# Axial attention: four heads of scores in one contraction, probabilities as the standing operand, and the copies of a unit divided anew

### What is the reference?

```python
B, H, W, C = 16, 56, 56, 64;  NH, KD, FF = 8, 8, 256
def masa(x):
    q, k, v = x @ q_w + q_b, (x @ k_w + k_b) * KD ** -0.5, x @ v_w + v_b
    lepe = dwconv5x5(v)
    # heads: (b, h, w, NH, KD)
    attn_w = softmax(einsum('bhqnd,bhknd->bhnqk', qh, kh) + mask_w)
    vw     = einsum('bhnqk,bhknd->bhnqd', attn_w, vh)
    attn_h = softmax(einsum('bqwnd,bkwnd->bwnqk', qh, kh) + mask_h)
    out    = einsum('bwnqk,bknwd->bqwnd', attn_h, vw)
    return (out + lepe) @ out_w + out_b
x = x + dwconv3x3(x)
x = x + masa(layernorm(x))
return x + gelu(layernorm(x) @ fc1_w + fc1_b) @ fc2_w + fc2_b
```

### What was edited?

Heads are kept in their natural order (the weights are no longer interleaved). The transposed scores use keys laid out for four heads in 128 rows (each head's 8 channels four times: high, high, low, low) against queries (high, low, high, low); a matmul covers four heads, 224 columns. The products are taken with the probabilities standing and the values moving; they come out upright, in two banks that alternate by chunk. The copies of their turned form and the transposes are gone. The projections alternate between two banks. The copies that spread queries and keys are made anew: eight copies of 32 rows build the query layout and eight of 32 rows put it in place (64 and 16 rows before), eight of 32 rows build the keys' (four of 64 before), and GpSimd's queue issues five of the eight copies for the maxima scores (two before), all those that place queries (four of eight before) and the keys' (none before), in two consecutive chunks.

```diff
-            def view(t):
-                return t[0:n, at:at + C].rearrange("p (d s) -> p d s", d=KD)
-            a = src[0:n, 0:C].rearrange("p (s d) -> p d s", d=KD)
+            def view(t):
+                return t[0:n, at:at + C]
+            a = src[0:n, 0:C]
...
-        pvt_ps = al.ps("pvt_ps", [128, 2, 256], F32)
-        pv_ps = al.ps("pv_ps", [128, 8 * 128], F32)
-        pj = [al.ps("pj", [128, 512], F32)[:, :], pv_ps[:, 512:1024]]
+        pv_ps = [al.ps(f"pv_ps{u}", [128, 512], F32) for u in range(2)]
+        pj = [al.ps(f"pj{u}", [128, 512], F32)[:, :] for u in range(2)]
...
-        K_SP, K_POOL = range(0, 6), range(6, NH)
-        Q_SP, Q_POOL = range(0, 4), range(4, NH)
+        K_SP, K_POOL = range(0, 3), range(3, NH)
...
-            return pj[which if i.rows and i.at == 0 else 0]
+            return pj[which]
...
+        def every_fourth(t, first, e):
+            return bass.AP(tensor=t[:, :, :].tensor, offset=(2 * first + e) * UW, ap=[[8 * UW, 32], [1, UW]])
...
-        def fill_q(eng, i, w, heads, s_in):
-            wait(eng, hq_in[w], unit_count(i, 32))
+        def fill_q(eng, i, w):
+            wait(eng, q4_in[w], unit_count(i, 128))
             wait(eng, st_done, cnt(i, 2 * w + 1, 7, 7 - 28))
-            for s in heads:
-                eng.dma_start(head_rows(qx[w], QX_ROW[w], s, 2 * KD, s * UW),
-                              head_rows(q_hilo[w], UW, s, 2 * KD, 0)).then_inc(s_in[w], 16)
+            for s in range(NH):
+                rows = slice(32 * (s % 4), 32 * (s % 4) + 32)
+                eng.dma_start(qx[w][rows, s, :], q4[w][rows, s // 4, :]).then_inc(qx_in_sw[w], 16)
+
+        def fill_k4(eng, i, w, e):
+            wait(eng, qk_low, cnt(i, 2 * w + 1, 2, 2))
+            wait(eng, st_done, cnt(i, 2 * w + 1, 7, 7 - 28))
+            rows = slice(C + 32 * e, C + 32 * e + 32)
+            for y, part in enumerate((qk_hi[w], qk_hi[w], qk_lo[w], qk_lo[w])):
+                eng.dma_start(every_fourth(k4[w], y, e), part[rows, :]).then_inc(k4_in_sw[w], 16)
...
-                sp.dma_start(q_hilo[w][0:C, :], qk_hi[w][0:C, :]).then_inc(hq_in[w], 16)
-                sp.dma_start(q_hilo[w][C:2 * C, :], qk_lo[w][0:C, :]).then_inc(hq_in[w], 16)
-
-            def keys_twice(i, w):
...
-                for y in range(2):
-                    sp.dma_start(k_hi2[w][C * y:C * y + C, :], qk_hi[w][C:2 * C, :]).then_inc(k2_in[w], 16)
-                    sp.dma_start(k_lo2[w][C * y:C * y + C, :], qk_lo[w][C:2 * C, :]).then_inc(k2_in[w], 16)
+                for e in range(2):
+                    for y, part in enumerate((qk_hi[w], qk_lo[w], qk_hi[w], qk_lo[w])):
+                        sp.dma_start(every_fourth(q4[w], y, e), part[32 * e:32 * e + 32, :]).then_inc(q4_in[w], 16)
...
-                if v % 2 == 0:
-                    if is_there(*n4):
-                        keys_and_units(n4[0], w)
-                        queries(n4[0], w)
+                if v % 2 == 0 and is_there(*n4):
+                    keys_and_units(n4[0], w)
+                if v % 2 and is_there(*n3):
+                    queries(n3[0], w)
...
                 if v % 2 == 0 and is_there(*n2):
-                    fill_q(pool, n2[0], 1 - w, Q_POOL, qx_in_sw)
-                if v % 2 == 0 and is_there(*n4):
-                    fill_k(pool, n4[0], w, K_POOL, kx_in_sw)
+                    fill_q(pool, n2[0], 1 - w)
+                    fill_k4(pool, n2[0], 1 - w, 0)
+                if v % 2 and is_there(*n1):
+                    fill_k4(pool, n1[0], 1 - w, 1)
+                if v % 2 and is_there(*n3):
+                    fill_k(pool, n3[0], w, K_POOL, kx_in_sw)
...
-                for n, k in enumerate((k_hi2[w], k_lo2[w])):
+                for e in range(2):
+                    four = slice(4 * e, 4 * e + 4)
                     for r in range(2):
                         ln = line_of(v, r, j)
-                        ins = pe.matmul(out[64 * r:64 * r + L].rearrange("p (s q) -> p s q", q=L),
-                                        k[:, L * ln:L * ln + L], q[:, :, ln, :], start=False, stop=n == 1)
+                        ins = pe.matmul(out[64 * r:64 * r + L].rearrange("p (s q) -> p s q", q=L)[:, four, :],
+                                        k4[w][:, e, L * ln:L * ln + L], q[:, four, ln, :], start=False, stop=e == 1)
...
-                    for h in range(2):
-                        for a in range(4):
+                    for a in range(4):
+                        for h in range(2):
                             at = VW * j + 36 * a + 18 * h
-                            ins = pe.matmul(pvt_ps[32 * a:32 * a + 18, n % 2, 64 * h:64 * h + L], vx[v][:, at:at + 18],
-                                            prob[n % 4][:, 4 * h + a, :], start=True, stop=True)
+                            ins = pe.matmul(pv_ps[v % 2][64 * h:64 * h + L, 18 * (4 * j + a):18 * (4 * j + a) + 18],
+                                            prob[n % 4][:, 4 * h + a, :], vx[v][:, at:at + 18], start=True, stop=True)
...
-            def turn_products(i, v):
...
-            def take_products(g):
...
             def normalise(i, v):
...
-                wait(dve, sel_done, cnt(i, v, 1, 1))
-                got = pv_ps[0:120, 0:PAIRS * 128].rearrange("p (n k) -> p n k", k=32)[:, :, 0:18]
+                wait(dve, pv_done, groups(pair(i, v, PAIRS)))
+                got = pv_ps[u][0:120, 0:PAIRS * 72].rearrange("p (n k) -> p n k", k=18)
```

More of the change, by code:

```diff
@@ L30 @@
 PW = VW // 2
-PVT = 10
 KXW = NH * UW
@@ L93, in __init__ @@
         self.q_unit1 = self.inputs[:, KXW:KXW + UW]
+        self.prob2 = self.inputs[:, KXW + UW:KXW + UW + 2 * S8].bitcast(F32).rearrange("p (s q) -> p s q", q=L)
         self.band_row, self.input_row = band, 4 * pixels
@@ L578, in attention_phase @@
         sb, sem = al.sb, al.sem
-        k_hi2 = [sb(f"k_hi2{w}", [128, UW], BF16) for w in range(2)]
-        k_lo2 = [sb(f"k_lo2{w}", [128, UW], BF16) for w in range(2)]
+        k4 = [sb(f"k4{w}", [128, 2, UW], BF16) for w in range(2)]
         q_unit = [setup.q_unit0[:, :], setup.shared.q_unit1]
@@ L583, in attention_phase @@
         qk_lo = [sb(f"qk_lo{w}", [128, UW], BF16) for w in range(2)]
-        q_hilo = [sb(f"q_hilo{w}", [128, UW], BF16) for w in range(2)]
+        q4 = [sb(f"q4{w}", [128, 2, UW], BF16) for w in range(2)]
         kx, mvt = setup.shared.kx, setup.shared.mvt
         qx = [setup.shared.qx0, sb("qx1", [128, NH, UW], BF16)[:, :, :]]
-        KX_ROW = [setup.shared.band_row, setup.shared.input_row]
-        QX_ROW = [setup.shared.band_row, KXW]
         mneg = [sb(f"mneg{u}", [64, 2, L], BF16) for u in range(2)]
@@ L592, in attention_phase @@
         mm = [sb(f"mm{u}", [128, PAIRS * NH], BF16) for u in range(2)]
-        prob = [sb(f"prob{t}", [128, NH, L], F32) for t in range(3)] + [setup.mask_f[0]]
-        pvt = sb("pvt", [128, PVT, 2, 64], F32)
+        prob = [sb(f"prob{t}", [128, NH, L], F32) for t in range(2)] + [setup.shared.prob2, setup.mask_f[0]]
         rec = [sb(f"rec{u}", [128, PAIRS * NH], F32) for u in range(2)]
@@ L609, in attention_phase @@
         kmask_in, kmask_put = setup.kmask_in, [sem(f"kmask_put{w}") for w in range(2)]
-        pvt_clear = sem("pvt_clear")
+        pv_clear = sem("pv_clear")
         mvt_set = [sem(f"mvt_set{u}") for u in range(2)]
@@ L615, in attention_phase @@
         kx_in_sw = [sem(f"kx_in_sw{w}") for w in range(2)]
-        qx_in = [sem(f"qx_in{w}") for w in range(2)]
         qx_in_sw = [sem(f"qx_in_sw{w}") for w in range(2)]
         qu_in = [sem(f"qu_in{w}") for w in range(2)]
-        hq_in = [sem(f"hq_in{w}") for w in range(2)]
-        k2_in = [sem(f"k2_in{w}") for w in range(2)]
+        q4_in = [sem(f"q4_in{w}") for w in range(2)]
+        k4_in_sw = [sem(f"k4_in_sw{w}") for w in range(2)]
         mx_first = sem("mx_first")
@@ L731, in attention_phase @@
         VALUES_AT = {1: 0, 4: 1}
-        TURN_AT = 2
         NORMALISE_AT = 3
@@ L753, in fill_k @@
             for s in heads:
-                eng.dma_start(head_rows(kx[w], KX_ROW[w], s, KD, s * UW), head_rows(qk_hi[w], UW, C + s, KD, 0)).then_inc(s_in[w], 16)
-        def fill_q(eng, i, w, heads, s_in):
-            wait(eng, hq_in[w], unit_count(i, 32))
+                eng.dma_start(kx[w][KD * s:KD * s + KD, s, :], qk_hi[w][C + KD * s:C + KD * s + KD, :]).then_inc(s_in[w], 16)
+        def fill_q(eng, i, w):
+            wait(eng, q4_in[w], unit_count(i, 128))
             wait(eng, st_done, cnt(i, 2 * w + 1, 7, 7 - 28))
-            for s in heads:
-                eng.dma_start(head_rows(qx[w], QX_ROW[w], s, 2 * KD, s * UW),
-                              head_rows(q_hilo[w], UW, s, 2 * KD, 0)).then_inc(s_in[w], 16)
+            for s in range(NH):
[7 more added lines that the diff above has]
+                eng.dma_start(every_fourth(k4[w], y, e), part[rows, :]).then_inc(k4_in_sw[w], 16)
         def mask_k(eng, n, s):
@@ L838, in queries @@
                 wait(sp, qk_low, cnt(i, 2 * w + 1, 2, 2))
```

(75 more changed lines are left out.)

14 lines of the change are left out of this document (removed).

### Where does the old version spend its time?

One profiled execution on the slowest core, in us unless ns is written; L12 is line 12 of the kernel. 1 busy time (PEld: TensorE's weight loads), 2 busy tenths in 40 slices (PEclk: granted clock), 3 DMA queues, 4 the chain that ended last, 5 costly groups with the idle time before them and its releaser, 6 DMA issues. The chain is left out here.

```text
span 376.6 us, 13022 instructions; the slowest of 8 cores (373.5 to 376.6 us)
## 1 busy us (share of the span) xinstructions
PE 286.9 (76%) x5318; PEld 188.9 (50%) x5318; DVE 251.8 (67%) x470; ACT 246.0 (65%) x466; POOL 168.0 (45%) x229
## 2 busy tenths in 40 slices
PE   2966601557589899888889999999669785777994
PEld 2766601421346555354544555555457775445663
DVE  4949978686546667776886566561269596688721
ACT  5992845488367678875667667666469725367871
POOL 8589888373032321313203141311064991259960
PEclk9998655555689999999999999999955696669999
DMA  3962076305677667756645675631149618001112
GB/s 80 182 137 45 5 158 146 91 21 140 139 154 154 140 128 135 154 108 152 130 106 121 126 161 122 144 58 25 23 100 183 125 30 147 4 0 26 45 44 66
DMA packets 82579, 38.16 MB, mean 101 GB/s; under 512 B 74072, under 2 KB 76440, under 8 KB 82520
## 3 DMA queue, kind: packets, MB, share of 16 engines
q1 hardware_dynamic: 79348, 35.02, 44.9%
q0 software_dynamic: 2496, 2.20, 2.3%
q10 hardware_dynamic: 676, 0.11, 0.2%
HBM read 9.08 MB, written 8.03 MB: 45 GB/s over the span
## 5 line engine op out<-in xcount | busy, mean ns | idle before, releaser
L1238 DVE TENSOR_REDUCE att_mm<-att_s_ps 128x8 bf16<-128x448 f32 x112 | 68.8, 622 | 39.5 <-PE att_s_ps L989 36.1
L1132 ACT ACTIVATE att_prob<-att_st_ps 128x448 f32<-128x448 f32 x84 | 45.1, 542 | 24.9 <-PE att_st_ps L1023 23.8
L782 POOL DMA_DIRECT2D band_lo<-att_mneg x16 | 8.3, 524 | 77.6 <-ACT att_mneg L1120 70.1
L1038 PEld LDWEIGHTS att_pvt_ps<-att_prob,set_vx 128*18 128x18 f32 x1344 | 18.7, 98 | 26.7 <-ACT set_mask_f L1132 10.1
L1038 PE MATMUL att_pvt_ps<-att_prob,set_vx 128*18 128x56 f32 x1344 | 27.7, 216 | 4.9 <-ACT set_mask_f L1132 2.7
L1114 ACT ACTIVATE att_qk_hi<-att_pj,set_bias 128x392 bf16<-128x392 f32 x28 | 16.4, 586 | 20.8 <-PE att_pj L940 20.5
L1219 DVE SCALAR_TENSOR_TENSOR att_qk_lo<-att_pj,set_bias,att_qk_hi 128x392 bf16<-128x392 f32 x28 | 17.4, 622 | 15.7 <-ACT att_qk_hi L1114 15.6
L1146 ACT ACTIVATE set_vx<-att_vf 56x224 f32<-56x224 f32 x64 | 25.8, 404 | 1.2
L940 PE MATMUL att_pj<-xn,set_w 128*64 128x392 bf16 x112 | 17.7, 397 | 11.2 <-DVE att_qk_lo L1219 6.4
L989 PE MATMUL att_s_ps<-band_hi,set_q_unit 120*56 120x448 bf16 x112 | 23.1, 413 | 4.1 <-DVE att_mm L1238 2.2
L989 PE MATMUL att_s_ps<-inputs 120*56 120x448 bf16 x112 | 21.2, 367 | 2.4 <-issue 2.3
(11 more groups left out here) (240 smaller groups left out, 860.9 us busy)
## 6 DMA issues: line engine op xcount, KB each, us to landing
att_k_hi<-att_qk_hi SPq DMA_DIRECT2D x16, 196.0 KB, 3.5
att_k_lo<-att_qk_lo SPq DMA_DIRECT2D x16, 196.0 KB, 4.2
pos_total<-inputs SPq DMA_DIRECT2D x4, 448.0 KB, 7.2
inputs<-in_x SPq DMA_DIRECT2D x16, 105.0 KB, 3.9
inputs<-v_scratch SPq DMA_DIRECT2D x16, 105.0 KB, 3.5
x_scratch<-pos_total SPq DMA_DIRECT2D x16, 98.0 KB
att_q_hilo<-att_qk_hi SPq DMA_DIRECT2D x8, 196.0 KB, 3.2
att_q_hilo<-att_qk_lo SPq DMA_DIRECT2D x8, 196.0 KB, 3.7
```

The source lines that it names most:

```text
L1038: ins = pe.matmul(pvt_ps[32 * a:32 * a + 18, n % 2, 64 * h:64 * h + L], vx[v][:, at:at + 18], prob[n % 4][:, 4 * h + a, :], start=True, st ...
L1132: act.activation(out, src, ACT.Exp).then_inc(exp_done, 1)
L1238: dve.tensor_reduce(mm[v % 2][:, NH * j:NH * j + NH], s_ps[j % 2][:, 0:S8].rearrange("p (s k) -> p s k", k=L), AX.X, ALU.max).then_inc(max ...
```

### How long did it take before?

| what | value |
|---|---|
| time, median of 3 runs | 378.91 us (378.21 to 379.51) |
| the profiled execution | 378.46 us, span of its slowest core 376.6 us |
| busy of the span | PE 76%, DVE 67%, ACT 65%, POOL 45% |
| mean granted TensorE clock | 0.855 to 0.865 of full speed |
| ACT copies of the turned products (L1154) | 56, 19.9 us in all |
| ACT exponentials (L1132, one of two groups) | 542 ns each |
| DVE row maxima (L1238) | 622 ns each |

### What did the forecast say?

TensorE was taken to set attention's pace: 16 x 1.6 = 25 us less, with 3 us taken back by products and 3 to 4 by first-unit copies, net about 18 us: 361 us, 8 times in 10 between 351 and 371.

### What happened to the run time?

New time over old: 1.024, so slower.

The changed kernel takes 387.98 us (median; 384.68 to 388.42) against 378.56 us beside it: ratio 1.024, 95% interval 1.017 to 1.031, so 2.4% slower. 361 us had been forecast. In some executions of a kernel the cores of one die run longer at a lower clock; the ratios here leave these out, so that they can differ a little from the quotient of two medians.

The account below looks back on a forecast made before the run.

Parts of the forecast that it names:

- the sum: Attention: 16 x 1.6 = 25 us less, 3 us back for products, 3 to 4 for the first unit; net about 18.
- the price of the new copies: First unit: query and key copies all in GpSimd's queue at 0.49 us each, costing another 3 to 4 us.
- the step from TensorE's work to time: Attention: of 30 to 36 us, not all comes through; two pairs about 2.3 us against 2.5, 25 us less with transposes.
- TensorE sets the pace: Attention stage: TensorE busy 47.6 of 50 us, against 35.6 for ScalarE and 29.6 for VectorE; 112 pairs fill about 157 us.
- one wait: Attention: 1.39 us pass from a pair's last score matmul to the product needing its exponentials; TensorE will wait there longer.
- The scores: Transposed scores: high and low keys in one contraction, one 0.19 us step less a pair, 21 us of TensorE work.
- The products: Two pairs' products: 56 columns loaded instead of 18; 0.52 us stays or grows by 0.1, 0 to 6 us in all.
- the transposes (15 us): End of each chunk: seven transposes, 0.91 us to the next matmul, go; 16 x 0.91 = 15 us.
- the ScalarE copies (20 us): ScalarE: loses 20 us of copies.
- The rival: DMA and GpSimd's queue: copies land late, TensorE waits some 3 us a unit, clock halves for a while; 385 us, slower 0.06.

### Why was the prediction wrong?

**The main cause.** The forecast was 361 us, faster; measured was 388 us, 2.4% slower. What made the change slower is the place of the new key copies in GpSimd's queue. The queue works in order; the second half of a unit's keys stood behind eight copies that place queries, which themselves waited for SyncE's copies, and behind the row maxima. TensorE waited 9.4 us for keys on the slowest core (7.8 us on the mean of the eight), up to 4.4 us at once, and behind that wait its clock was at half. With nothing altered but that both halves of the keys are issued ahead of the queries, the kernel took 376.2 us, 3.1% less (ratio to before 0.992 instead of 1.024). On the slowest cores it all came at the end: at 251 us both kernels had reached the same pair; then the changed one waited 4.4 us and took 24.5 us for the last unit at a clock of 0.50, where the other took 16.1 us at 1.00. With the order left and the key copies cut to a quarter of their width the kernel still took 382.7 us, so lateness came from the order first and from bytes second.

**The steps that failed.** Two terms of the sum make up the 27 us, to within 1 us. The first, 12 us, is the price of the new copies: the prediction charged them 3 to 4 us, for issuing them in the first unit, and nothing after it. With the same work on TensorE (the products changed and the scores' columns halved) but every copy as before, a kernel that leaves out a part of each head's score took 372.4 us, ratio 0.982; so the copies as the change made them cost some 16 us, about 12 of them by their order. In the first unit they cost less than charged: the first pair starts 1.8 us later (mean of the eight cores). The second, 16 us, is the step from TensorE's work to time: without the copies' term the sum gives 22 us less than before, and the kernel with every copy as before gives 6 us less.

**What bounds the kernel.** "TensorE sets the pace" was right for the kernel before (47.6 of 50 us busy, clock 1.00; its 112 pairs take 171 us, not 157, which doesn't enter the sum), and it was taken to hold after. It held only by a small margin. The sum (two pairs in 2.3 us instead of 2.5, 25 us less in all) counted TensorE's work and one wait, at a full clock throughout. With the products changed alone the kernel took 370.7 us; with the scores' columns halved as well, and every copy as before, 372.4 us: 21 us of TensorE's work vanished and the time stayed. In their place the waits for exponentials and row maxima doubled (from 8.5 to 18.3 us by the wait lists of a core of each), and the clock over 150 to 200 us fell from 0.98 to 0.88 (mean of the eight cores). Part of this is the pace of the exponentials: in the last unit, with few copies and a full clock, two pairs take 2.04 us instead of 2.22, so half of the 0.38 us saved comes through. Part is ScalarE itself waiting for values that a DMA brings (7.6 us a core instead of 4.6). And with the keys issued first and the query and key copies of the new layouts a quarter as wide (so that it works on old data), the same work on TensorE took 363.9 us: the two kinds of waits are 12.8 us there instead of 18.4, and 7 us of the saving come through. How much of the 21 us each of these takes was not separated: the products alone with narrow copies were not run.

**The scores.** One step of 0.19 us less a pair, 21 us in all: right as work (four matmuls of 224 columns take 0.19 us), worth nothing as time while every copy stayed as it was.

**The products.** Expected to stay at 0.52 us for two pairs, or to grow by 0.1. They took 0.85 us, 56 x 0.33 = 18 us of work instead of 0 to 6, where the sum has 3. The median weight load went from 98 ns (18 columns, f32) to 132 ns (56 columns). By the Trainium skill, "TensorE: Matmul & The Clock Gate", section on LDWEIGHTS, a load takes its columns over 1.2 in ns; an estimate from that is 15 ns for 18 columns and 47 ns for 56, 32 ns more. The trace agrees on the growth, 34 ns, and has about 84 ns more than the estimate in each. With the values standing again and nothing turned back, the kernel took 374.7 us, 13 us below the full change, so the new form did cost time in it. Whether by the loads alone isn't shown: with 18 columns standing the results went to four partition ranges in turn (from 0, 32, 64 and 96), with 56 standing to two (from 0 and 64), and no run changed one without the other. Even so the swap as a whole, with the transposes (15 us), the ScalarE copies (20 us) and the projections' waits (5 us) gone, is a gain: alone in the kernel before it gave 370.7 us, 1.9% less.

**The rival.** The other side was named: GpSimd issues 21 copies before the row maxima, copies land late, TensorE waits 3 us a unit, its clock falls to half for a while, 385 us. The kind of loss was right, and it had been given a chance of 0.06; that the figure lies only 3 us from the measured one is in part luck. The waits for keys came to 9.4 us in eight units, not to 24 us, and the 21 copies stand in two groups, of 12 and 9, with row maxima between them, so that the late ones are the keys behind the queries. Bytes mattered too. With the keys issued first the change is 4 us slower than the kernel with the same work on TensorE and every copy as before (376.2 against 372.4 us); this is what is left for its 896 rows a unit instead of 640 and for their new queue. With all new copies at a quarter of their width as well, 363.9 us were reached, 3.0% below the same order with full width, but these copies then carry only half of the bytes that they carry in the kernel before. Over 200 to 250 us the DMA engines are busy 74% of the time in the changed kernel against 57% before, and other transfers are late with them. One was the read of the row attention behind the turn to columns, for which ScalarE waited 4.5 us at once at full width (the slowest core) and at most 0.5 us at a quarter (any core). By the Trainium skill, "Trainium Kernel Development and Optimization", section Key Constraints, copies issued from different engines share the same 16 DMA engines. The traces agree in that the new queue gave no relief: GpSimd's moved 12.18 MB instead of 1.90 over 100 to 260 us, all queues 24.86 MB instead of 20.07, and the share of the engines rose.

**The clock.** The prediction put half-clock stretches into the rival alone. On the slowest core the granted clock was 0.90 over 200 to 250 us and 0.59 over 250 to 277 us, where the kernel before had 1.00 up to the end of its attention at 271 us. By the Trainium skill, "TensorE: Matmul & The Clock Gate", section "HAM oscillation — how this bites in real kernels", matmuls behind a wait for a transfer can start at the low clock; the trace agrees, with 0.50 from 255.7 us on, directly behind the wait of 4.4 us.

**Not settled.** How the 12 us that the narrower copies bring divide among the single transfers that land sooner (row maxima, row attention, keys for the maxima scores) was not tried one by one. The traces say where they lie: on the mean of the eight cores 5 of them in the first unit of the columns, which takes 20.5 us instead of 25.4. Nor was the new score layout run with the old products. Why the clock came back on some cores and not on others isn't shown.

### What carries over to other kernels?

Where one engine is 95% busy and its neighbours 60 to 70%, look first at what it would wait for if it were faster, and don't count the gain beyond it in full: here half of it came through where nothing else was in the way, and none over the whole kernel. A queue that works in order is part of the critical path: before moving copies to it, list what stands ahead of each one, and what that in turn waits for; put the copy whose data is ready and whose reader is nearest first. Price a wait of several microseconds on TensorE at its length, plus some of the work behind it at half the clock: here 1.4 to 1.9 us behind some waits and 8.4 us behind others.

### What did the runs show of the hardware?

After the wait of 4.4 us the clock stayed at 0.50 to the end of the stage, for over 20 us, though TensorE's records fill whole stretches (5.00 of 5 us from 260 to 265 us and from 265 to 270 us); in the kernel with the keys first the same work ran at 1.00 while busy 15.49 of 18 us. So a busy TensorE in a profile can be a slow one: at half the clock the products of two pairs stand with 1.69 us, at the full clock with 1.01. Nor did the length of the wait decide it. Of two cores of the same execution one waited 3.65 us and ran its last unit at 0.50 in 24.5 us; the other waited 3.75 us, ran at 0.57 from 255 to 260 us and at 1.00 from there, and took 17.9 us.

Standing operands of 56 f32 columns with 18 moving took 0.43 us for the 16 records of a pair; the other way round, 18 standing and 56 moving, it was 0.26 us. The same columns in all cost more here when the many are loaded and the few are moved; the first form wrote to two partition ranges in turn and the second to four, and which of the two differences costs the time isn't shown.
